# Segment one-hots and segment table of a small transformer kernel laid over all 128 partitions

## Chip, cores and metric

The kernel runs on 1 core of one Trainium2 chip. The metric is the device time of one execution in microseconds (us), less is better. Time before: 274.25 us, the median of 3 runs (273.88 to 275.31).

## What is computed

Token embedding with layer norm, one attention layer, one mixture-of-experts layer, for 16 sequences of 128 tokens with 256 features. The change touches the embedding alone, and of it the term `W_seg[seg]`:

```python
emb = W_word[src] + W_pos[:seq_len][None, :, :] + W_seg[seg]      # W_seg is 3 x 256
mu = jnp.mean(emb, axis=-1, keepdims=True)
var = jnp.mean(jnp.square(emb - mu), axis=-1, keepdims=True)
out = (emb - mu) * jax.lax.rsqrt(var + LN_EPS) * gamma + beta
...
h = tok(x, mask); h = h + attn(layernorm(h)); h = h + moe(layernorm(h))
```

## The kernel before, in words

The 16 sequences lie in `h` as 128 partitions (tokens) by 16 by 256, and are worked off in 8 pairs. Pair by pair the kernel does embedding and its layer norm (DVE, with the power -0.5 on POOL), normalises again for attention (ACT writes `xn`), transposes it (PE, L498), multiplies by `wq` (PE, L664), and goes on through scores, probabilities, values, projection (L635), routing and the scatter to the experts' rows. A second part walks 39 slots of the experts, a third gathers the results. The order on each engine is written out by hand, and engines meet only at semaphores.

Two ways lead to the segment embedding. Pairs 3 to 7 are gathered by POOL: indirect DMAs of words and of segments are added to the positions that SP has put into `h`. Pairs 0 to 2 (FIRST = 3) have the words gathered into `h` alone (`early_words`, L387), while PE makes position plus segment: `segment_rows` runs, for each of the 6 sequences, one matmul of the identity with `pos_rows` (L673) and one of the segment's one-hots with `seg_table` (L674) into the same bank. `add_segments` (L1030, DVE) then adds a pair's bank to `h`, and the statistics of the layer norm (L1017 to L1022) follow.

What PE needs for it comes so: SP sends `widx`, `pos_rows` (L312), the ids of the first 6 sequences, 768 numbers, to partitions 0 to 2 (`seg_ids`, L313), the table `w_seg`, 3 x 256, to partitions 0 to 2 of `y` (`seg_table`, L314), then `sidx`, `gam` (L316) and `bet` (L317). ACT's queue sends `cf`, `wq`, `cb`, `wp`, `bg`, `wg` at the same time. DVE compares the ids with the partition's number (L1005), which gives `seg_one_hot`; it waits for both of SP's transfers on `seg_rows_in`. PE starts with `zeros(4)` (L681), products of a blank tile that nothing reads, then waits for `seg_picked`, makes the 12 products for 6 sequences, and runs one more `zeros`. After that it waits for `xn` of pair 0.

Of the kernel before, what the change touches and what calls it, by code (L numbers as in the profile page):

```python
# [7 lines left out]
ALU = mybir.AluOpType  # L8
# [4 lines left out]
I32 = mybir.dt.int32  # L13
# [3 lines left out]
P = 128  # L17
SEQS = 16
# [16 lines left out]
SEGS, FIRST = 3, 3  # L35
# [21 lines left out]
C_ROW = C_CS + P  # L57
# [23 lines left out]
def attention_moe_program(nc, x_idx, seg_idx, w_word, w_pos, w_seg, gamma, beta, w_qkv, w_proj,  # L81
# [4 lines left out]
    with ExitStack() as ctx:  # L86
        def sb(name, shape, dt=F32):
            return ctx.enter_context(nc.sbuf_tensor(name, shape, dt))

        def sem(name):  # L90
            return ctx.enter_context(nc.semaphore(name))
# [5 lines left out]
        cf = sb("cf", [P, C_WIDTH])  # L97
# [7 lines left out]
        h = sb("h", [P, SEQS, D])  # L105
# [37 lines left out]
        y = sb("y", [P, 2, D])  # L143
# [50 lines left out]
        word_ids_in, seg_ids_in, seg_rows_in = sem("word_ids_in"), sem("seg_ids_in"), sem("seg_rows_in")  # L194
        pos_rows_in = sem("pos_rows_in")
        seg_picked, seg_product, segments_summed = sem("seg_picked"), sem("seg_product"), sem("segments_summed")
# [5 lines left out]
        half_ready, vz_ready, filled, blank_ready = sem("half_ready"), sem("vz_ready"), sem("filled"), sem("blank_ready")  # L202
# [41 lines left out]
        def bc(ap, n, axis):  # L244

            ap = ap.unsqueeze(axis)
            shape = list(ap.shape)
            shape[axis] = n
            return ap.broadcast_to(shape)
# [11 lines left out]
        prob_f = prob.rearrange("p a g n -> p (a g n)")  # L261
        b1_f, b2_f = biases[:, 0, :], biases[:, 1, :]
        visits = [prob_f.rearrange("p (t d) -> p t d", d=D), later]
        early = 2 * FIRST * P
        seg_ids, seg_one_hot = prob_f[0:SEGS, 0:early].bitcast(I32), prob_f[0:SEGS, early:2 * early]
        seg_table, pos_rows = y[0:SEGS, 0, :], h[:, SEQS - 1, :]


        def bank(n):
# [21 lines left out]
        def write_padding(eng, first, end):  # L291

            eng.wait_ge(pad_row_ready, 1)
            _, ends = nc.values_load_multi_w_load_instructions(
                pad_row[0:1, first:end], engines=[eng.engine], min_val=0, max_val=EXPERTS * CAP - P,
                skip_runtime_bounds_check_because="an expert has between none and all of the tokens")
            for at in ends:
                eng.dma_start(x_rows[bass.ds(at, P), :], pad_rows[:]).then_inc(padding_written, 16)
# [4 lines left out]
        @block.sync  # L303
        def _(sp):
            sp.dma_start(widx[:], x_idx).then_inc(word_ids_in, 16)


            def positions(n):
                a, b = POS[n]
                sp.dma_start(h[:, a:b, :], bc(w_pos, b - a, 1)).then_inc(positions_in[n], 16)  # L310

            sp.dma_start(pos_rows, w_pos).then_inc(pos_rows_in, 16)  # L312
            sp.dma_start(seg_ids, seg_rows.partition_broadcast(SEGS)).then_inc(seg_rows_in, 16)  # L313
            sp.dma_start(seg_table, w_seg).then_inc(seg_rows_in, 16)  # L314
            sp.dma_start(sidx[:], seg_idx).then_inc(seg_ids_in, 16)
            sp.dma_start(gam[:], gamma.partition_broadcast(P)).then_inc(norms_in, 16)  # L316
            sp.dma_start(bet[:], beta.partition_broadcast(P)).then_inc(norms_in, 16)  # L317
            for t in range(2 * FIRST - 2):
                sp.wait_ge(words_added[t], 16)
            for n in range(len(POS)):  # L320
                if POS[n][1] == SEQS:
                    sp.wait_ge(seg_product, FIRST)
                positions(n)

            for dst, src, done, landed in ((w1_lo, w1, w1_in, (words_added[5], words_added[7])),
                                           (w2_lo, w2, w2_in, (segments_added[7], segments_added[9]))):
                for k in range(KC):
                    sp.wait_ge(landed[k], 16)
                    sp.dma_start(dst[:, k, :].bitcast(F32).rearrange("p (e d) -> p e d", e=EXPERTS),
                                 src.rearrange("e (k p) d -> k p e d", p=P)[k]).then_inc(done, 16)  # L330
            sp.wait_ge(segments_added[11], 16)
            sp.dma_start(b1_f, b1.rearrange("e d -> (e d)").partition_broadcast(P)).then_inc(biases_in, 16)
            sp.dma_start(b2_f, b2.rearrange("e d -> (e d)").partition_broadcast(P)).then_inc(biases_in, 16)
            sp.wait_ge(filled, 4)
            sp.dma_start(x_rows[EXPERTS * CAP:, :].rearrange("(n p) c -> p n c", p=P),
                         bc(pad_rows[:], SPARE, 1)).then_inc(padding_written, 16)
            write_padding(sp, 0, 4)
            sp.wait_ge(table_steps, TABLE_STEPS)

            def slot_at(s):  # L340
                return sp.value_load(slot_row[0:1, bass.ds(s, 1)], min_val=0, max_val=EXPERTS * CAP + (SPARE - 1) * P)

            def load_slot(row, n):
                sp.dma_start(slot_x[:, n, :], x_rows[bass.ds(row, P), :]).then_inc(slot_in[n], 16)

            def next_slot(s, n):
                row = slot_at(s)
                sp.wait_ge(slot_transposed, s - XBUF + 1)
                sp.wait_ge(to_row_ready, s - XBUF + 1)
                load_slot(row, n)  # L350

            first_rows = [slot_at(s) for s in range(XBUF)]
            sp.wait_ge(padding_written, 16 * (EXPERTS + 1))
            for n in range(RBUF):
                sp.wait_ge(rows_sent[n], 16 * 2 * TOPK * (PAIRS // RBUF))
            for s in range(XBUF):
                load_slot(first_rows[s], s)
            whole = SLOTS - SLOTS % XBUF
            with sp.Fori(XBUF, whole, XBUF) as s:
                for n in range(XBUF):  # L360
                    next_slot(s + n, n)
            for s in range(whole, SLOTS):
                next_slot(s, s % XBUF)


            sp.wait_ge(ring_steps, RING_STEPS)
            sent = [sp.value_load(ring_wait[0:1, c:c + 1], min_val=16, max_val=16 * RINGS) for c in range(2 * YBUF)]

            def wait_for_slots(k):

                for n in range(YBUF):
                    sp.wait_ge(slot_sent[n], sent[k * YBUF + n])

            back = y_rows.rearrange("(t p k) d -> k p t d", k=TOPK, p=P)
            wait_for_slots(0)
            n = SEQS // VISIT_DMAS
            for c in range(VISIT_DMAS):
                sp.dma_start(visits[0][:, n * c:n * (c + 1), :], back[0][:, n * c:n * (c + 1), :]).then_inc(first_visits_in[c], 16)
            wait_for_slots(1)
            for c in range(PAIRS):  # L380
                sp.dma_start(visits[1][:, 2 * c:2 * c + 2, :], back[1][:, 2 * c:2 * c + 2, :]).then_inc(second_visits_in[c], 16)
# [608 lines left out]
        def _(dve):  # L990
            V = nc.vector

            V.memset(blank[:], 0.0).then_inc(blank_ready, 1)  # L993
            V.memset(half[:], -0.5).then_inc(half_ready, 1)
            V.memset(tiny[:], 1e-30).then_inc(tiny_ready, 1)
            V.memset(seen[:], 0.0).then_inc(seen_ready, 1)
# [5 lines left out]
            V.memset(vz_v[:, :, :, :, HD:HD + 1], 1.0).then_inc(vz_ready, 1)  # L1002
            dve.wait_ge(seg_rows_in, 32)
            dve.wait_ge(table_in, 16)
            V.tensor_scalar(seg_one_hot, seg_ids, cf[0:SEGS, C_ROW:C_ROW + 1], None, ALU.is_equal).then_inc(seg_picked, 1)  # L1005

            def low_weights(parts, c, high):

# [416 lines left out]
```

## Time and profile before

| what | before |
|---|---|
| median of 3 runs | 274.25 us (273.88 to 275.31) |
| the profiled execution's own time | 270.21 us |
| its span | 268.4 us |
| mean granted TensorE clock | 0.97 |
| busy: PE / DVE / ACT / POOL | 88% / 79% / 48% / 47% |

The span is the time from the first to the last instruction of the profiled execution; its own time is 1.8 us longer. Shares are of the span. Names in rows are those of the program (`ps` is PSUM, `prob` holds the segment ids and one-hots in the first microseconds, `y` the segment table, `h` also `pos_rows`). One matmul of fp32 data in the program is two records of a matmul and two of a weight load in the trace.

### The profile page before, as it was taken

How to read it: one execution, taken by the hardware profiler on the slowest of the kernel's cores; microseconds unless marked ns; L12 is line 12 of the kernel's file. 1: busy time of each engine (PE TensorE's matmuls, PEld its weight loads, DVE VectorE, ACT ScalarE, POOL GpSimd, SP SyncE). 2: the span in 40 equal slices, each digit the busy share in tenths (PEclk: the TensorE clock that was granted, in tenths of full speed). 3: DMA queues.
4: the chain of work that ended last, by engine and by line, in shares of the span. 5: the costliest groups of instructions: out<-in, count | busy, mean ns of one | idle time of the engine just before them, and what ended most of it. 6: DMA issues, size and time to landing. Idle time of an engine off the chain costs nothing.

```text
span 268.4 us, 6012 instructions
## 1 busy us (share of the span) xinstructions
PE 235.2 (88%) x1474; PEld 159.4 (59%) x1482; DVE 212.0 (79%) x719; ACT 129.0 (48%) x263; POOL 125.6 (47%) x125
## 2 busy tenths in 40 slices
PE   7979979999999999999799899699999999999000
PEld 3433526464656465755456444499999999998000
DVE  2597768988999999959736779588788888888594
ACT  1022686888787968877663300234343333442000
POOL 4355565565668761606062573025445454545200
PEclk9999999999999999999999999999999999999855
DMA  6547555636943320201020237244445545541998
GB/s 202 189 155 197 167 105 141 163 75 182 313 77 98 46 75 4 79 0 60 22 79 7 74 115 201 79 118 110 131 126 151 130 111 124 156 130 45 281 364 302
DMA packets 28505, 34.79 MB, mean 130 GB/s; under 512 B 3828, under 2 KB 25977, under 8 KB 28220
## 3 DMA queue, kind: packets, MB, share of 16 engines
q1 hardware_dynamic: 17900, 18.83, 24.7%
q0 software_dynamic: 6576, 11.84, 16.6%
q10 hardware_dynamic: 4000, 3.77, 4.2%
q8 instruction: 14, 0.23, 0.4%
q14 instruction: 15, 0.12, 0.2%
HBM read 21.92 MB, written 13.42 MB: 132 GB/s over the span
## 4 chain that ended last, share of the span: by engine, by line
PE 37%; issue 26%; POOL 18%; DMA 8%; DVE 5%; ACT 3%; SPq 1%; DVEq 0%; POOLq 0%
POOL x_rows L441 10%; PE ps L488 6%; PE ps L489 6%; PE ps L490 6%; POOL h L387 5%; PE ps L664 4%; DMA qst<-x_rows 3%; POOL rstd L414 3%; PE ps L752 3%; DVE h L1362 3%; DMA prob<-y_rows 2%; PE ps L773 2%; PE ps L542 2%; PE ps L559 2%; DMA x_rows<-rows,dest 2%
## 5 line engine op out<-in xcount | busy, mean ns | idle before, releaser
L470 POOL DMA_INDIRECT y_rows<-yd,to_row x39 | 38.4, 984 | 48.2 <-DVE yd L1355 46.9
L441 POOL DMA_INDIRECT x_rows<-rows,dest x32 | 31.5, 983 | 32.2 <-DVE dest L1211 24.4
L830 ACT ACTIVATE prob<-ps,rn 128x512 f32<-128x512 f32 x64 | 38.7, 687 | 8.9 <-remote 8.2
L817 ACT ACTIVATE xT_hi<-ps 128x256 fp32r<-128x256 f32 x39 | 15.0, 385 | 40.9 <-PE ps L752 40.9
L681 PE MATMUL ps<-blank 128*128 128x512 f32 x64 | 32.5, 644 | 1.4 <-DVE blank L993 1.4
L488 PE MATMUL ps<-w_hi,xT_hi 128*128 x78 | 25.4, 326 | 0.6 <-ACT xT_hi L817 0.6
L488 PE MATMUL ps<-w_hi,yT_hi 128*128 x78 | 25.1, 322 | 0.1
L965 ACT ACTIVATE yT_hi<-ps 128x256 fp32r<-128x256 f32 x39 | 15.0, 386 | 21.1 <-PE ps L773 20.6
L1314 DVE TENSOR_TENSOR xT_lo<-ps,xT_hi 128x256 fp32r<-128x256 f32 x39 | 16.6, 425 | 10.7 <-ACT xT_hi L817 10.0
L414 POOL TENSOR_TENSOR rstd<-var_e,half 128x2 f32<-128x2 f32 x16 | 12.2, 764 | 27.3 <-DVE var_e L1022 27.2
L387 POOL DMA_INDIRECT h<-w_word,widx x16 | 21.9, 1369 | 6.6 <-issue 3.7
L664 PE MATMUL ps<-wq,xT 128*128 128x384 f32 x64 | 22.0, 487 | 0.8 <-ACT xT L817 0.8
L489 PE MATMUL ps<-w_lo,xT_hi 128*128 x78 | 22.0, 282 | 0.0
L490 PE MATMUL ps<-w_hi,xT_lo 128*128 x78 | 22.0, 282 | 0.0
L490 PE MATMUL ps<-w_hi,yT_lo 128*128 x78 | 22.0, 281 | 0.0
L489 PE MATMUL ps<-w_lo,yT_hi 128*128 x78 | 21.9, 281 | 0.0
L681 PEld LDWEIGHTS ps<-blank 128*128 128x128 f32 x64 | 12.2, 205 | 13.2 <-issue 11.5
L1017 DVE BATCH_NORM_STATS2 bn<-h 128x6 f32<-128x256 f32 x48 | 18.0, 417 | 0.4
L542 PE MATMUL ps<-qT,kT 32*128 32x512 f32 x128 | 18.3, 640 | 0.0
L1346 DVE SCALAR_TENSOR_TENSOR yT_lo<-ps,yT_hi 128x256 fp32r<-128x256 f32 x39 | 16.6, 424 | 1.4
L387 POOL DMA_INDIRECT h<-w_seg,sidx x10 | 16.3, 1626 | 3.0 <-issue 1.8
L752 PE MATMUL ps<-cf,qst 128*128 128x128 f32 x78 | 15.4, 279 | 2.3 <-DMA qst<-x_rows 2.2
(139 smaller groups left out, 559.9 us busy)
## 6 DMA issues: line engine op xcount, KB each, us to landing
qst<-x_rows SPq DMA_DIRECT2D x39, 129.0 KB, 2.4
w_lo<-w SPq DMA_DIRECT2D x4, 1024.0 KB, 5.7
biases<-b SPq DMA_DIRECT2D x2, 1024.0 KB, 7.2
prob<-y_rows SPq DMA_DIRECT2D x4, 512.0 KB, 5.7
later<-y_rows SPq DMA_DIRECT2D x8, 256.0 KB, 7.1
out<-h ACTq DMA_DIRECT2D x8, 256.0 KB, 3.1
h<-w_pos SPq DMA_DIRECT2D x2, 512.0 KB, 3.6
x_rows<-pad_rows SPq DMA_DIRECT2D x1, 903.0 KB, 13.7
```

The costliest lines, as they stand in the source:

```text
L387: nc.gpsimd.indirect_dma_start(out=h[:, t, :], out_offset=None, in_=table, in_offset=bass.IndirectOffsetOnAxis(ap=idx[:, t:t + 1], axis=0) ...
L414: nc.gpsimd.tensor_tensor(out_ap, in_ap, half[:, 0:2], ALU.pow).then_inc(done, 1)
L441: nc.gpsimd.indirect_dma_start(out=x_rows, out_offset=bass.IndirectOffsetOnAxis(ap=dest[:, t, k:k + 1], axis=0), in_=rows[:, t % (2 * RBUF ...
L470: nc.gpsimd.indirect_dma_start(out=y_rows, out_offset=bass.IndirectOffsetOnAxis(ap=to_row[:, t:t + 1], axis=0), in_=slot_y[:, n, :], in_of ...
L488: nc.tensor.matmul(out_ap, ah, bh, start=k == 0, stop=False)
L489: nc.tensor.matmul(out_ap, ah, bl, start=False, stop=False)
L490: last = nc.tensor.matmul(out_ap, al, bh, start=False, stop=k == n - 1)
L542: nc.tensor.matmul(bank(S_BANK + g), kT[r, a, :], qT[r, a, :], start=True, stop=False)
L664: last = nc.tensor.matmul(ps[:, QKV_BANK + a, 0:QKV], xT[:, k, a, :], wq[:, k, :], start=(k == 0), stop=(k == KC - 1))
L681: nc.tensor.matmul(bank(ZERO_BANK), blank[:, 0:P], blank[:], start=True, stop=True)
L752: last = nc.tensor.transpose(ps[:, SX + b, k * P:(k + 1) * P], slot_x[:, n, k * P:(k + 1) * P], ident)
L830: nc.scalar.activation(prob[:, a, g, :], bank(S_BANK + g), ACT.Exp, scale=rn[:, p % 2, c:c + 1]).then_inc(probs_ready[a], 1)
```

## The change

The ids go to all 128 partitions instead of 3, the one-hots are made on all 128 (those of partitions 3 to 127 come out zero, as no id is that large), and the table lies over 128 partitions, with zeros below its three rows. DVE writes these zeros in one more memset, and SP waits for it before it sends `w_seg`. The products at L674 (L675 after) then contract over 128 rows instead of 3. Nothing else is changed, and no instruction changes its place.

```diff
-        seg_ids, seg_one_hot = prob_f[0:SEGS, 0:early].bitcast(I32), prob_f[0:SEGS, early:2 * early]
-        seg_table, pos_rows = y[0:SEGS, 0, :], h[:, SEQS - 1, :]
+        seg_ids, seg_one_hot = prob_f[:, 0:early].bitcast(I32), prob_f[:, early:2 * early]
+        seg_table, pos_rows = y[:, 0, :], h[:, SEQS - 1, :]
...
-            sp.dma_start(seg_ids, seg_rows.partition_broadcast(SEGS)).then_inc(seg_rows_in, 16)
-            sp.dma_start(seg_table, w_seg).then_inc(seg_rows_in, 16)
+            sp.dma_start(seg_ids, seg_rows.partition_broadcast(P)).then_inc(seg_rows_in, 16)
+            sp.wait_ge(blank_ready, 2)
+            sp.dma_start(seg_table[0:SEGS, :], w_seg).then_inc(seg_rows_in, 16)
...
             V.memset(blank[:], 0.0).then_inc(blank_ready, 1)
+            V.memset(seg_table, 0.0).then_inc(blank_ready, 1)
...
-            V.tensor_scalar(seg_one_hot, seg_ids, cf[0:SEGS, C_ROW:C_ROW + 1], None, ALU.is_equal).then_inc(seg_picked, 1)
+            V.tensor_scalar(seg_one_hot, seg_ids, cf[:, C_ROW:C_ROW + 1], None, ALU.is_equal).then_inc(seg_picked, 1)
```

## Rows read from the trace of the kernel before

**Rows 1.** The page: span, and the granted clock in 40 slices.
```profile
span 268.4 us, 6012 instructions
...
PEclk9999999999999999999999999999999999999855
```

**Rows 2.** Chain of waits, 0 to 24 us: start us, us, what.
```profile
12.13 0.89 POOL rstd L414
...
16.17 1.10 ACT xn L846 x2
```

**Rows 3.** Timeline, 0 to 25 us: start, length, engine, instruction, idle before it.
```profile
0.88 0.48 DVE L993 MEMSET blank<- 128x512 f32 x1 [0.88 <-PEq L1419]
...
1.42 6.26 PE L681 MATMUL ps<-blank 128*128 128x512 f32 x8 [1.42 <-DVE blank L993]
...
1.64 0.35 SPq L313 DMA_DIRECT2D prob<-seg_rows  x1
...
1.94 0.27 DVE L998 MEMSET pad_rows<- 128x256 f32 x1
2.03 0.24 SPq L314 DMA_DIRECT2D y<-w_seg  x1
...
3.22 0.43 SPq L317 DMA_DIRECT2D bet<-beta  x1
...
6.48 0.84 DVE L1005 TENSOR_SCALAR prob<-prob,cf 3x768 f32<-3x768 int32 x1 [4.07 <-DMA y<-w_seg]
...
7.52 0.62 PE L673 MATMUL ps<-h,cf 128*128 128x256 f32 x2
...
8.07 0.69 PE L674 MATMUL ps<-y,prob 3*128 3x256 f32 x2
...
10.15 0.69 DVE L1030 TENSOR_TENSOR h<-h,ps 128x512 f32<-128x512 f32 x1 [2.83 <-PE ps L674]
...
11.96 0.88 DVE L1048 SCALAR_TENSOR_TENSOR h<-h,mv,gam 128x256 f32<-128x256 f32 x2
...
14.96 1.13 PE L681 MATMUL ps<-blank 128*128 128x512 f32 x2
...
17.32 0.66 PE L498 MATMUL ps<-cf,xn 128*128 128x128 f32 x4 [1.23 <-ACT xn L846]
...
21.41 2.74 PE L681 MATMUL ps<-blank 128*128 128x512 f32 x6
```

**Rows 4.** Stretches: us, busy PE, PEld, DVE, ACT, POOL, granted clock, DMA share, GB/s.
```profile
3.00:4.00 1.00, 1.00 (x2) 0.34 (x1) 0.00 (x0) 0.00 (x0) 0.69 (x1) 1.00 0.98 308
4.00:5.00 1.00, 1.00 (x3) 0.34 (x2) 0.00 (x0) 0.00 (x0) 0.69 (x2) 1.00 1.05 376
5.00:6.00 1.00, 1.00 (x3) 0.48 (x2) 0.00 (x0) 0.00 (x0) 0.69 (x1) 1.00 0.98 308
...
16.00:17.00 1.00, 0.08 (x1) 0.00 (x0) 1.00 (x5) 0.83 (x2) 0.88 (x1) 1.00 0.61 202
```

**Rows 5.** DMA issues, 0 to 9 us: KB, us from issue to landing.
```profile
wq<-w_qkv ACTq DMA_DIRECT2D x1, 384.0 KB, 4.3
...
bet<-beta SPq DMA_DIRECT2D x1, 128.0 KB, 5.9
```

**Rows 6.** DMA issues, 10 to 15 us.
```profile
h<-w_pos SPq DMA_DIRECT2D x1, 512.0 KB, 3.8
h<-w_pos SPq DMA_DIRECT2D x1, 256.0 KB, 2.7
```

**Rows 7.** Line L387 (word gathers), 4.5 to 5.5 us.
```profile
L387 POOL DMA_INDIRECT h<-w_word,widx x1: 963/963/963, 4.7 to 4.7; - x1
...
DMA to landing us min/median/max: 5.0/5.0/5.0
```

**Rows 8.** Chain of waits, 0 to 60 us.
```profile
49.73 1.92 PE ps L635 x8
...
57.24 2.58 PE ps L664 x8
```

## Prediction

> **What bounds the kernel now.** I read the page first: the span is 268.4 us and the granted clock stands at 9 or more tenths in all but the last three slices [rows 1], so whatever the change does, it does it in the first microseconds, where the segment products stand, and the question is whether the rest of the program moves with them. The chain of waits answers that. It runs from POOL's first power at 12.13 us to ACT's `xn` at 16.17 [rows 2], and PE had been idle for 1.23 us when `xn` let it start the transposes at 17.32 [rows 3]. So until 17 us PE does not set the pace; DVE's line of statistics does. And that line begins at L1030 at 10.15 us, after 2.83 us of idle time that PE's product L674 ended. The products in turn wait for the one-hots: DVE was idle for 4.07 us until the transfer of `w_seg` let L1005 start at 6.48. The path is thus: SP's two transfers land (6.48), L1005 (0.84 us), PE's first four products (7.52 on), L1030 (10.15), then everything. There is no loose joint behind it: each step up to `xn` waits for the one before, and pair 0 feeds all later stages. I take a shift of L1030 to be a shift of the end by as much.
>
> **The change, part by part.** Times below are against the profiled execution, whose own time is 270.21 us; that is 4.04 us under the median of 274.25. I add the sum to the median, since no step here depends on what makes the two differ.
>
> *The memset of 128 x 256.* An equal one, L998, took 0.27 us [rows 3]. It stands behind the memset of `blank`, which ends at 0.88 + 0.48 = 1.36 us, so the table is zero at about 1.6 us. PE waits for the first count of that semaphore alone and starts as before. DVE's other memsets end 0.27 us later, near 2.7 us, in front of an idle time of 4.07 us: nothing. SP waits for it after it has issued the ids at 1.64 to 1.99 us, and sends `w_seg` at 2.03: the wait is over when it gets there. Nothing either; `sidx`, `gam` and `bet` are queued behind it on SP, and stay where they are. If DVE started late by 0.4 us the cover would be gone, and `w_seg` would go out as much later.
>
> *The ids to 128 partitions.* 9 KB become 384 KB, 375 KB more (384,000 bytes) on SP's queue, ahead of `w_seg`. These fall into 3 to 6 us, where the DMA engines are busy for 0.98 to 1.05 of the time at 308 to 376 GB/s, mean 331 [rows 4]. There is no room, so the bytes cost their time: 384,000 / 331 = 1.16 us at the mean, 384,000 / 376 = 1.02 at the best stretch. A quiet queue says the same: from 256 to 512 KB the landing went from 2.7 to 3.8 us [rows 6], 1.1 us for 256 KB. Bounds: below, 0, if the ids used time in which the queue now waits (`wq` with the same 384 KB landed 4.3 us after its issue [rows 5], and 1.64 + 4.3 = 5.9 us is before 6.48); above, 2.4 us, if ACT's queue, which has `cb` and `wp` waiting, takes half of the engines' time while the ids go through (384,000 / 165). I take 1.0, by the 376 GB/s row, as the ids come in pieces of 3 KB. `w_seg` lands at about 7.5 us.
>
> *L1005 on 128 partitions.* It takes the same 768 elements of each partition, and partitions work side by side: DVE's memset takes 0.48 us for 128 x 512, and 0.84 us for 3 x 768 is already the price per column. 0; at most some hundredths.
>
> *The products.* Seen from the timeline, the first two products start at 7.52 and 8.07 us [rows 3]; from 8.07 to the last `zeros` at 14.96 there are 11 of them, so (14.96 - 8.07) / 11 = 0.626 us each, for two records. The same size without a change of rows is L635, 128 rows by 256 columns: 8 records in 1.92 us, 0.48 for two [rows 8]. L664 with 384 columns takes 2.58 us for 8 [rows 8], 0.645 for two, or 0.215 for each 128 columns, so 256 columns alone are 0.43: in L635 the weight loads cost 0.05 per product, in the segment products 0.20. What differs is that 3 rows and 128 rows alternate. I take it that with 128 rows everywhere each product falls to 0.48, a gain of 0.145. L1030 needs the first four products: 4 x 0.145 = 0.58 us. The other eight (1.16 us) end in front of PE's idle 1.23 us and give nothing. Bounds: 0 and 0.58 on the path.
>
> A rule of the Trainium skill speaks against this term: by its page TensorE: Matmul & The Clock Gate (The mechanism) a weight load overlaps a running matmul only where the two use different row groups, and 128 rows leave no group free. By that rule the full-height products would gain nothing, and the sum would be +1.0. L635, whose loads have 128 rows too, shows 0.05 us per product for them [rows 8], so the trace does not agree here. The Trainium skill's page TensorEngine Tiling (Key Properties) also says that a change of the tiling mode drains the engine; the 0.20 us per product where 3 and 128 rows alternate agrees with it.
>
> *What else waits at L1030.* The word gathers of pair 0: the second was issued at 4.73 us and landed 5.0 us later, at 9.7 [rows 7]. That is 0.4 us before L1030; the added bytes can push it to 9.7 + 1.0 = 10.7 at most. `bet` lands at 3.22 + 5.9 = 9.1 us [rows 5] and is wanted at 11.96: +1.0 is covered.
>
> *Sum.* L1005 at 7.5, L1005's end at 8.3, the products from 8.5, four of them 1.92 us, L1030 at 8.5 + 1.92 + 0.13 = 10.55 by PE and up to 10.7 by the gather, against 10.15. Net +1.0 - 0.58 = +0.4, and with half a chance for the gather +0.5 us. That is 270.7 for the profiled execution and **274.7 us** for the median, 0.2% slower, which a measurement of this kernel can't tell from no change (its limit is about 0.5%, 1.37 us).
>
> **The rivals.**
> - *The products don't get faster* (the row-group rule above, or a price that lies with the one-hots). For: the trace has no product of alternating, equal heights. Against: L635. +1.0 us, 275.25: within the limit. Chance 0.17.
> - *The ids are hidden.* For: `wq`'s 4.3 us. Then L1030 moves forward until the gather at 9.7 stops it: -0.4 us, 273.85, within the limit. Against: a DMA share of 1 from 3 to 6 us. Chance 0.07.
> - *Slower: the ids share the engines with ACT's queue and hold back `w_seg`.* `w_seg` is three rows, but it stands behind 384 KB on SP's queue. At half rate it lands 2.4 us later, at 8.9 us; less 0.58 that is +1.8 us: 276.05 us, 0.66% slower. It decides from the point where L1005 starts after 6.48 + 1.37 + 0.58 = 8.4 us. For: `bet`, 128 KB, took 5.9 us to land [rows 5]. Against: `cb` and `wp` are only 480 KB, and a full half is an upper bound. It would bring a second harm: PE's first `zeros` end at 7.68 us, and its gap would grow past the 1.23 us before 17.32, which left the granted clock at 1.00 [rows 3, 4]. The first eight blank records took 6.26 us, 0.78 each, where six later ones took 2.74, 0.46 each [rows 3]: the first ones ran at the lower level of 1.2 GHz, though the granted clock reads 1.00 there, and a fall back to it would stretch the products to at least twice 0.43, some 0.9 us each. Chance 0.13.
> - *Faster: all 12 products count.* 12 x 0.145 = 1.74 us, if PE's end and not `xn` set the start of attention and the ids were hidden besides: 272.5 us, 0.63% faster. Against: the 1.23 us of idle time, and the DMA share. Chance 0.09, with anything else that makes it faster.
>
> **How the numbers follow.** My forecast has 0.54, the rivals 0.17, 0.07, 0.13 and 0.09. Same is 0.54 + 0.17 + 0.07 = 0.78, slower 0.13, faster 0.09. The range reaches from 273.1 us (hidden ids, and 0.7 us for the scatter of a median of three) to 276.4 us (half rate, and 0.35 us for the scatter); it leaves out the faster rival and the clock's fall.
>
> **What would show each step.** In the profile of the changed kernel: L1005, now L1007, has 128x768 and still takes 0.84 us, but starts near 7.5 us, with `w_seg` as what ended the wait; the products start 0.48 us apart; L1030, now L1032, starts at 10.5 to 10.7 us; PE's granted clock stays at 1.00. The 384 KB of ids would land at about 7 us. Wrong would be: L1007 at 6.5 us (the ids were hidden) or after 8.4 us; products still 0.63 us apart; a time beyond the shift of L1032 by over 0.5 us either way, which would mean that the start does not carry through to the end.

## The result and the profile after

| what | before | changed |
|---|---|---|
| median of all runs | 274.06 us (20 runs, 269.68 to 276.93) | 274.35 us (20 runs, 271.88 to 276.85) |
| ratio, changed to before | | 1.0079, 95% interval 1.0041 to 1.0117 |
| the profiled execution's own time | 270.21 us | 275.23 us |
| its span | 268.4 us | 273.4 us |
| mean granted clock in it | 0.970 | 0.952 |

The ratio takes only runs within 1.5% of a kernel's own fastest, which are 8 of the 20 before and 19 of the 20 after, so it sets the best runs of one against nearly all of the other; the medians here and below are over all runs. By them the change moved the time by +0.3 us, 0.1%; by the ratio the changed kernel is 0.8% slower, and the interval leaves out 1. The forecast was 274.7. That the two profiles are 5 us apart is the part to be explained.

Timeline of the changed kernel, first 25 us; it answers to [rows 3]. Lines are one higher than before from L314 on, and two from L995 on (L1005 is L1007, L1030 is L1032, L673 and L674 are L674 and L675, L498 is L499).

```profile
1.37 0.27 DVE L995 MEMSET y<- 128x256 f32 x1
...
1.42 5.32 PE L682 MATMUL ps<-blank 128*128 128x512 f32 x8 [1.42 <-DVE blank L994]
...
2.11 0.35 SPq L315 DMA_DIRECT2D y<-w_seg  x1
...
8.18 0.62 DVE L1007 TENSOR_SCALAR prob<-prob,cf 128x768 f32<-128x768 int32 x1 [5.50 <-DMA y<-w_seg]
...
8.95 0.67 PE L674 MATMUL ps<-h,cf 128*128 128x256 f32 x2 [2.21 <-DVE prob L1007]
...
9.46 0.59 PE L675 MATMUL ps<-y,prob 128*128 128x256 f32 x2
...
9.89 0.59 PE L674 MATMUL ps<-h,cf 128*128 128x256 f32 x2
...
11.87 0.69 DVE L1032 TENSOR_TENSOR h<-h,ps 128x512 f32<-128x512 f32 x1 [3.07 <-DMA h<-w_word,widx]
...
14.21 1.02 PE L682 MATMUL ps<-blank 128*128 128x512 f32 x2
...
19.03 1.11 PE L499 MATMUL ps<-cf,xn 128*128 128x128 f32 x4 [3.80 <-ACT xn L847]
```

The memset and SP's wait cost next to nothing, as `w_seg` goes out at 2.11 in place of 2.03. L1007 starts 1.70 us later than L1005 did. The products now start 0.43 us apart, and the filler ends at 15.23 in place of 16.09. L1032 starts 1.72 us later, and it is the word gather that ends its wait. `xn` follows by as much, so PE's idle time before L499 grows from 1.23 to 3.80 us.

Stretches of the changed kernel, columns as in [rows 4]:

```profile
17.00:18.00 1.00, 0.00 (x0) 0.00 (x0) 0.79 (x3) 0.12 (x1) 0.82 (x2) 1.00 0.77 263
18.00:19.00 1.00, 0.00 (x0) 0.00 (x0) 0.97 (x6) 0.97 (x2) 0.84 (x1) 0.69 0.07 25
19.00:20.00 1.00, 0.97 (x4) 0.71 (x4) 0.78 (x3) 0.00 (x0) 0.88 (x1) 0.50 0.35 98
20.00:25.00 5.00, 4.22 (x8) 2.30 (x8) 2.58 (x8) 0.60 (x1) 2.43 (x3) 0.50 0.65 200
25.00:26.00 1.00, 1.00 (x4) 0.61 (x3) 0.00 (x0) 0.11 (x1) 1.00 (x1) 0.90 0.82 154
...
175.00:178.00 3.00, 2.50 (x12) 2.27 (x13) 1.21 (x4) 0.57 (x3) 0.00 (x0) 0.56 0.12 36
```

The granted clock fell to the lower level, 1.2 GHz, while PE stood idle, stayed there until shortly after 25 us, and fell once more at 175. The chain of waits shows what the first fall cost. Of the kernel before:

```profile
18.75 2.83 PE ps L664 x8
...
41.20 1.07 PE ps L542 x8
```

Of the changed kernel:

```profile
20.92 4.95 PE ps L665 x8
...
45.47 1.07 PE ps L543 x8
```

The queries, keys and values of pair 0 started 2.17 us later and took 4.95 us in place of 2.83, so they ended 4.29 us later; at the scores of a later pair, 41.20 against 45.47 us, the lag is 4.27. So nothing is made up for on the way, and the second fall at 175 us brings it to 5.0. Of these 5 us, 1.7 are the late start and 2.6 what the fall near 18 us costs; the 0.7 left came after 175 us, and I put them down to the second fall.

### The profile page after: what moved, and what is told of

Same layout as the page of the kernel before. It is cut to its first block, busy times and chain, and to the rows that moved or that the text cites. A ratio compares the mean times of both kernels' runs of the same rounds, so it can differ in the third digit from the quotient of the medians.

```text
span 273.4 us, 6021 instructions
## 1 busy us (share of the span) xinstructions
PE 237.4 (87%) x1482; PEld 163.0 (60%) x1482; DVE 212.1 (78%) x720; ACT 128.8 (47%) x263; POOL 126.6 (46%) x125
## 4 chain that ended last, share of the span: by engine, by line
PE 42%; issue 25%; POOL 18%; DMA 6%; DVE 5%; ACT 3%; SPq 1%; DVEq 0%; POOLq 0%
POOL x_rows L442 10%; PE ps L489 7%; PE ps L490 7%; PE ps L491 7%; PE ps L665 5%; POOL h L388 4%; PE ps L753 4%; POOL rstd L415 3%; PE ps L774 3%; DMA prob<-y_rows 2%; DVE h L1364 2%; PE ps L543 2%; PE ps L560 2%; PE ps L545 2%; DMA x_rows<-rows,dest 2%
## 5 line engine op out<-in xcount | busy, mean ns | idle before, releaser
L442 POOL DMA_INDIRECT x_rows<-rows,dest x32 | 32.5, 1015 | 32.2 <-DVE dest L1213 24.4
L682 PE MATMUL ps<-blank 128*128 128x512 f32 x64 | 31.5, 627 | 1.4 <-DVE blank L994 1.4
L489 PE MATMUL ps<-w_hi,xT_hi 128*128 x78 | 26.1, 335 | 0.5 <-ACT xT_hi L818 0.5
L665 PE MATMUL ps<-wq,xT 128*128 128x384 f32 x64 | 24.2, 525 | 0.8 <-ACT xT L818 0.8
L1337 DVE TENSOR_TENSOR y<-ps,biases 128x256 f32<-128x256 f32 x39 | 16.3, 418 | 2.4 <-PE ps L491 2.1
L665 PEld LDWEIGHTS ps<-wq,xT 128*128 128x128 f32 x64 | 12.7, 208 | 8.7 <-issue 1.8
```

The source lines that it names most:

```text
L442: nc.gpsimd.indirect_dma_start(out=x_rows, out_offset=bass.IndirectOffsetOnAxis(ap=dest[:, t, k:k + 1], axis=0), in_=rows[:, t % (2 * RBUF ...
L489: nc.tensor.matmul(out_ap, ah, bh, start=k == 0, stop=False)
L665: last = nc.tensor.matmul(ps[:, QKV_BANK + a, 0:QKV], xT[:, k, a, :], wq[:, k, :], start=(k == 0), stop=(k == KC - 1))
L682: nc.tensor.matmul(bank(ZERO_BANK), blank[:, 0:P], blank[:], start=True, stop=True)
```

## The experiments

My theory after this reading: the late ids delay the start, the shorter products leave a hole in front of `xn`, and the clock falls in it. The rivals were the transfer alone, the height alone, and another hole. There are four sets of runs, each on a chip of its own, in which the kernels were run in alternation with the kernel before; only medians of one set stand side by side without more. The ratio is to the kernel before of the same set, and is made as in the section on the result. The last column counts runs with a mean granted clock under 0.95; in the best executions, with no fall ahead of the end, it is 0.97.

| kernel | ids to | rows of the products | blank products behind | median, us | range, us | ratio, 95% interval | clock under 0.95 |
|---|---|---|---|---|---|---|---|
| set 1: before | 3 | 3 | 1 | 274.91 | 270.04 to 277.50 |  | 20 of 35 |
| t1_ids_wide_products_3 | 128 | 3 | 1 | 276.54 | 271.29 to 279.69 | 1.0046 (0.9972 to 1.0121) | 10 of 12 |
| h1_height_alone | 3 | 128 | 1 | 273.91 | 272.90 to 275.62 | 1.0077 (1.0041 to 1.0114) | 7 of 12 |
| f1_change_with_filler | 128 | 128 | 5 | 272.44 | 270.77 to 273.43 | 1.0015 (0.9983 to 1.0046) | 0 of 12 |
| b1_before_with_filler | 3 | 3 | 2 | 274.22 | 270.12 to 278.49 | 0.9999 (0.9945 to 1.0053) | 6 of 12 |
| set 2: before | 3 | 3 | 1 | 274.61 | 270.20 to 277.31 |  | 18 of 29 |
| a1_change_again | 128 | 128 | 1 | 274.89 | 272.48 to 279.25 | 1.0031 (0.9994 to 1.0067) | 8 of 12 |
| h2_height_with_filler | 3 | 128 | 5 | 271.38 | 270.41 to 272.32 | 0.9960 (0.9923 to 0.9998) | 0 of 12 |
| k64_half_height_filler | 3 | 64 | 2 | 271.97 | 269.89 to 273.49 | 0.9921 (0.9884 to 0.9959) | 0 of 12 |
| m1_also_filler_at_170 | 3 | 128 | 5, and 14 for 12 at 160 us | 270.40 | 270.15 to 270.77 | 0.9876 (0.9828 to 0.9924) | 0 of 6 |
| set 3: before | 3 | 3 | 1 | 275.10 | 270.00 to 276.62 |  | 16 of 29 |
| k3_rows_filler | 3 | 3 | 2 | 272.68 | 270.43 to 276.08 | 1.0028 (0.9982 to 1.0074) | 3 of 12 |
| k32_rows_filler | 3 | 32 | 2 | 271.41 | 269.39 to 277.33 | 0.9971 (0.9923 to 1.0018) | 3 of 12 |
| f2_change_filler_again | 128 | 128 | 5 | 272.50 | 271.40 to 273.53 | 1.0041 (1.0008 to 1.0074) | 0 of 12 |
| set 4: before | 3 | 3 | 1 | 272.88 | 270.10 to 275.57 |  | 6 of 17 |
| m3_change_both_fillers | 128 | 128 | 5, and 14 for 12 | 271.73 | 270.97 to 273.43 | 1.0005 (0.9972 to 1.0037) | 0 of 12 |

### The transfer alone

```diff
...
-            sp.dma_start(seg_ids, seg_rows.partition_broadcast(SEGS)).then_inc(seg_rows_in, 16)
+            sp.dma_start(seg_ids, seg_rows.partition_broadcast(P)).then_inc(seg_rows_in, 16)
...
```

This is against the kernel before. The one-hots are made from partitions 0 to 2 of the ids; all else is as before.

> The ids go to 128 partitions, the products stay on 3 rows. Gap theory (the late ids shift the start by 1.7 us, and the short full-height products leave PE idle for so long before xn that the granted clock falls): L1005 starts at 8.2 us and L1030 at 11.8, but the products still take 0.63 us each and with the filler last until 17.6 us, so PE waits for xn for about 1.5 us and the granted clock stays at 1.00 in the first 30 us; pair 0's L664 takes 2.8 us; in all +1.7 us over the kernel before. Rival (the transfer does all of it, clock included): the clock falls here too, L664 takes 4.6 us or more, +4 us in the profile.

Timeline, and stretches, of this kernel:

```profile
7.63 0.61 DVE L1005 TENSOR_SCALAR prob<-prob,cf 3x768 f32<-3x768 int32 x1 [5.21 <-DMA y<-w_seg]
...
11.07 0.69 DVE L1030 TENSOR_TENSOR h<-h,ps 128x512 f32<-128x512 f32 x1 [2.83 <-DMA h<-w_word,widx]
...
12.74 0.69 PE L674 MATMUL ps<-y,prob 3*128 3x256 f32 x2
...
14.04 1.22 PE L674 MATMUL ps<-y,prob 3*128 3x256 f32 x2
...
15.19 1.22 PE L673 MATMUL ps<-h,cf 128*128 128x256 f32 x2
...
21.19 2.82 PE L664 MATMUL ps<-wq,xT 128*128 128x384 f32 x8 [0.78 <-ACT xT L817]
```
```profile
13.00:14.00 1.00, 1.00 (x4) 0.33 (x3) 0.77 (x3) 0.00 (x0) 0.89 (x1) 0.95 0.89 255
14.00:15.00 1.00, 1.00 (x3) 0.50 (x2) 0.96 (x3) 0.00 (x0) 0.88 (x1) 0.50 1.08 355
```

Neither expectation came true as a whole. The clock did fall, but not in a hole: it fell near 14 us, in the middle of the products, with PE at work, and the products went from 0.63 to 1.15 us apart (the pair of records that took 0.69 us takes 1.22). It was back at its upper level by 21 us, so L664 took 2.82 us, as the gap theory has it and not its rival; yet the profiled run, 275.36 us, is 5.2 us over the profiled run of before, and the rival had said 4. Part of my theory falls with this: among products of 3 rows the clock can fall without any gap. The median is 1.6 us over the kernel before. That is near the size of the late start, but the clock is low in 10 of 12 runs against 20 of 35, so it is not the late start alone that these 1.6 us hold.

### The height alone

Against the changed kernel:

```diff
-        seg_ids, seg_one_hot = prob_f[:, 0:early].bitcast(I32), prob_f[:, early:2 * early]
+        seg_ids, seg_one_hot = prob_f[0:SEGS, 0:early].bitcast(I32), prob_f[:, early:2 * early]
...
-            sp.dma_start(seg_ids, seg_rows.partition_broadcast(P)).then_inc(seg_rows_in, 16)
+            sp.dma_start(seg_ids, seg_rows.partition_broadcast(SEGS)).then_inc(seg_rows_in, 16)
...
+            V.memset(seg_one_hot, 0.0).then_inc(blank_ready, 1)
+            dve.wait_ge(blank_ready, 3)
             dve.wait_ge(seg_rows_in, 32)
...
-            V.tensor_scalar(seg_one_hot, seg_ids, cf[:, C_ROW:C_ROW + 1], None, ALU.is_equal).then_inc(seg_picked, 1)
+            V.tensor_scalar(seg_one_hot[0:SEGS, :], seg_ids, cf[0:SEGS, C_ROW:C_ROW + 1], None, ALU.is_equal).then_inc(seg_picked, 1)
```

> The ids go to 3 partitions as before; DVE zeroes the one-hots of the other partitions beforehand; the products have 128 rows. Gap theory: L1005's successor starts at 6.5 us, the products take 0.43 us each and end near 12.7, the filler near 13.7; L1030's successor starts at 9.75 us (the word gather ends its wait), xn is ready near 16.9: PE is idle for 3.1 us, and the granted clock falls to the lower level before pair 0's queries, keys and values, which then take 4.6 us or more in place of 2.8: slower than before by about 2 us although it starts 0.4 us earlier. Rival (height is harmless, the transfer is all): the clock stays at 1.00 and the time is 0.4 us under before.

Timeline and stretches of this kernel:

```profile
6.30 0.61 DVE L1009 TENSOR_SCALAR prob<-prob,cf 3x768 f32<-3x768 int32 x1 [2.82 <-DMA y<-w_seg]
...
12.31 1.02 PE L682 MATMUL ps<-blank 128*128 128x512 f32 x2
...
17.29 1.12 PE L499 MATMUL ps<-cf,xn 128*128 128x128 f32 x4 [3.95 <-ACT xn L847]
...
19.18 4.50 PE L665 MATMUL ps<-wq,xT 128*128 128x384 f32 x8 [0.78 <-ACT xT L818]
```
```profile
15.00:16.00 1.00, 0.00 (x0) 0.00 (x0) 0.79 (x3) 0.00 (x0) 0.72 (x1) 0.87 0.97 324
16.00:22.00 6.00, 3.93 (x9) 2.35 (x10) 4.58 (x16) 1.69 (x3) 3.37 (x4) 0.50 0.40 117
```

The hole is there without the transfer, 3.95 us, and the clock falls in it, as the gap theory expects: L665 takes 4.50 us. But the median is not 2 us over the kernel before; it is 1.0 us under it, which 12 runs don't tell from no change. Against the best runs of before it is slower, as expected: its fastest run is 272.90 us against 270.04, and the ratio is 1.0077. No run is as fast as the fastest of before, none as slow as its slowest. So the kernel before must be losing time as well, in runs that its one profile did not show.

### The filler

```diff
             for p in range(FIRST):
                 segment_rows(p)
-            zeros(1)
+            zeros(5)
```

This, too, is against the changed kernel.

> The changed kernel with 5 blank products behind the segment products in place of 1 (4 x 0.86 = 3.4 us more of PE). Gap theory: PE's idle time before xn falls from 3.8 to about 0.4 us, the granted clock stays at 1.00 in the first 30 us, pair 0's queries, keys and values take 2.8 us, and of the 5.0 us of the profiled pair some 2.6 come back: only the shift of 1.7 us is left at the start. Rival (the fall comes from the 2.2 us gap ahead of the products): the clock falls all the same.

With it the changed kernel never has a mean clock under 0.955; L665 takes 2.82 us again. The start is later than in the kernel before, but by less than the expected 1.7 us: L1032 stands at 10.82 against 10.15 us, and L665 at 19.64 against 18.75.

```profile
7.83 0.74 DVE L1007 TENSOR_SCALAR prob<-prob,cf 128x768 f32<-128x768 int32 x1 [5.14 <-DMA y<-w_seg]
...
8.72 0.67 PE L674 MATMUL ps<-h,cf 128*128 128x256 f32 x2 [1.95 <-DVE prob L1007]
...
10.82 0.69 DVE L1032 TENSOR_TENSOR h<-h,ps 128x512 f32<-128x512 f32 x1 [2.25 <-PE ps L675]
...
13.97 4.45 PE L682 MATMUL ps<-blank 128*128 128x512 f32 x10
...
18.26 0.60 PE L499 MATMUL ps<-cf,xn 128*128 128x128 f32 x4
...
19.64 2.82 PE L665 MATMUL ps<-wq,xT 128*128 128x384 f32 x8 [0.78 <-ACT xT L818]
```

L499 starts some 0.3 us after `xn` is ready, so the filler is a little long. Even so the median is 272.44 against 274.91 of the kernel before in the same set, and its slowest run, 273.43, is faster than 20 of the 35 runs of before. What four blank products bring is fewer runs at a low clock, and no better best run: by the ratio, 1.0015, this kernel and the one before are the same. The changed kernel without them had 5 of 20 runs under 0.95 in the first measurement and 8 of 12 later (a1), with them 0 of 12 here and 0 of 12 in f2. The rival, the hole ahead of the products, is out: that hole is still there (1.95 us in this profile), and no fall comes of it.

The same filler, one product of it, in the kernel before:

> The kernel before with 2 blank products behind the segment products in place of 1; its gap of 1.23 us shrinks to 0.4 us. Both theories: no fall of the clock at the start in either, the time within 0.3 us of before. If before's runs fall now and then at this place, this one is faster on average.

Stretches of this kernel:

```profile
13.00:14.00 1.00, 1.00 (x5) 0.58 (x4) 0.96 (x3) 0.00 (x0) 0.80 (x1) 1.00 0.96 336
14.00:15.00 1.00, 1.00 (x4) 0.50 (x3) 0.96 (x5) 0.00 (x0) 0.39 (x1) 0.87 0.46 132
15.00:16.00 1.00, 1.00 (x3) 0.47 (x2) 0.79 (x4) 0.45 (x1) 0.82 (x2) 0.50 0.48 156
```

The clock fell near 14.8 us, some 0.4 us behind the end of the last 3-row product and with PE busy all through. "No fall at the start" missed. The median of 274.22 is 0.7 us under before, with runs from 270.12 to 278.49, which 12 runs can't tell from no change. So one product of filler does not mend the kernel before, and in this profile the fall had no hole ahead of it.

### Height with filler, and how much height

> Full-height products, ids on 3 partitions as before, 5 blank products behind the segment products in place of 1. Theory (a: full height lifts TensorE's activity, so that the clock no longer falls during or after the products; b: the late ids cost 1.6 us; c: the gap behind the shorter products lets the clock fall, and filler mends it): no fall before 160 us in the profile, L1034 near 10.1 us, and the median of all runs about 1.6 us under the changed kernel with filler (272.4), near 270.8, against some 274.5 for the kernel before. Rival (filler alone explains the fast runs): the same 272.4.

It came out at 271.38, with no run over 272.32, against 274.61 of before; by the ratio, which is the harsher measure here, 0.9960. In its profile the granted clock is 1.00 in the first 30 us and from 160 to 180. The expectation was 270.8, and L1034 near 10.1 us; it stands at 10.44, where the word gather ended its wait.

The next three take the same tiles and 2 blank products, and differ in one number:

```diff
-                    last = nc.tensor.matmul(o, seg_one_hot[:, t * P:(t + 1) * P], seg_table, start=False, stop=True)
+                    last = nc.tensor.matmul(o, seg_one_hot[0:64, t * P:(t + 1) * P], seg_table[0:64, :], start=False, stop=True)
```

> As the height alone, but the products of the one-hots take 64 rows in place of 128, with 2 blank products behind. Theory by the pace (any other height than 128 breaks the overlap of loads): the products stay 0.63 us apart and the falls of the clock near 14 us return in part of the runs, median near 274. Rival (only heights of 32 rows or less are slow): 0.43 us apart and no fall.

> As the run with 64 rows, to the letter, but for the products of the one-hots, which take 3 rows. Theory (the low height itself lets the granted clock fall during or soon after the products, whatever the pace and the gap): medians near the kernel before, 274 to 275, mean clocks down to 0.93, and over 2 us slower than the 272.0 of 64 rows. Rival (the zeroed tiles or the filler made the 64-row kernel fast): about 272, like it.

> The same with 32 rows, of which 29 hold zeros. Theory (the rows of the array in use count, zeros or not, and 3 and 32 rows use the same part of it): like 3 rows, 274 to 275. Rival (what counts is the share of rows that the instruction names): between 3 and 64 rows, near 273.

Timelines, of 64 rows, then 32, then 3:

```profile
7.55 0.70 PE L675 MATMUL ps<-y,prob 64*128 64x256 f32 x2
8.17 0.70 PE L674 MATMUL ps<-h,cf 128*128 128x256 f32 x2
8.80 0.70 PE L675 MATMUL ps<-y,prob 64*128 64x256 f32 x2
```
```profile
8.02 0.69 PE L675 MATMUL ps<-y,prob 32*128 32x256 f32 x2
8.64 0.70 PE L674 MATMUL ps<-h,cf 128*128 128x256 f32 x2
9.27 0.69 PE L675 MATMUL ps<-y,prob 32*128 32x256 f32 x2
```
```profile
7.88 0.69 PE L675 MATMUL ps<-y,prob 3*128 3x256 f32 x2
8.51 0.70 PE L674 MATMUL ps<-h,cf 128*128 128x256 f32 x2
9.14 0.69 PE L675 MATMUL ps<-y,prob 3*128 3x256 f32 x2
```

With 64 rows, as with 32 and 3, products start 0.63 us apart, so each of these heights, beside 128, costs the 0.2 us; that half of the first theory is right. Its other half is not: at the same slow pace, 64 rows had no low clock in 12 runs. With 3 rows 3 of 12 had one, with 32 rows 3 of 12, and together with the same order of products in b1 it is 12 of 36 against 0 of 12. These come from three sets, but in the sets of 64 and of 3 and 32 rows the kernel before had nearly the same share, 18 and 16 of 29. The kernels with 128 rows and 5 blank products have 0 of 54 in all. PE's idle time ahead of L499 is 0.37 us in the profiles with 3 rows, with 32 rows and of h2, and 1.21 us in that with 64, so a shorter hole is not what the better ones share. The runs at 276.08 and 277.33 us have no like with 64 rows. But k3's median is 272.68, not the 274 to 275 that I expected, and k32's 271.41 lies under that of 64 rows; 12 runs don't tell medians apart where a few runs in 12 carry the loss. That the clock falls during or behind low products is seen in two profiles (t1, b1), and not in those of k3, k32 and the kernel before; that their height is the cause rests on the counts and is likely, not shown. Where between 32 and 64 rows it stops, and whether the share is really less with the filler of 2, stays open.

### The change again, and the price of the late ids

> The changed kernel, unchanged, beside the others on one chip, as a base. The gap theory expects a gap of about 3.8 us before xn and a fall of the clock at 15 to 19 us again, the ids landing near 7.9 us, and a median of all runs within 1 us of the kernel before.

> The changed kernel with 5 blank products again, beside the rows of the same call, for the price of the late ids alone: against the 271.4 of the full height with ids on 3 partitions and the same filler, this one should be 1.0 to 1.6 us slower, at 272.4 to 273, with L1007 starting between 7.6 and 8.5 us; 2 us or so faster than the kernel before.

Of the first, a1:

```profile
18.57 0.65 PE L499 MATMUL ps<-cf,xn 128*128 128x128 f32 x4 [2.99 <-ACT xn L847]
...
20.00 4.42 PE L665 MATMUL ps<-wq,xT 128*128 128x384 f32 x8 [0.78 <-ACT xT L818]
```

The changed kernel's gap ahead of L499 is 2.99 us in this profile, shorter than the 3.8 expected. The clock fell near 19.8 us, behind L499, and L665 takes 4.42 us, at the lower level once more. The median is 0.3 us over the kernel before, as in the first measurement. L1007 started at 8.54 us, later than expected. With filler it is at 272.50, against 272.44 the first time; with the ids on 3 partitions and the same filler it is 271.38. By these medians the late ids cost 1.1 us; they are of different sets, in which the kernel before stood at 275.10, 274.91 and 274.61.

```diff
-            zeros(12)
+            zeros(14)
```

> As the height with filler, and 14 blank products in place of 12 ahead of the slots, where PE stands idle for 1.7 to 3.2 us near 170 us in all profiles and the clock fell in five of six. Theory: the fall near 172 to 175 us goes or is seen less often, 1 us or so under the kernel with one filler only. Rival: the transposes and short waits behind the gap let the clock fall anyway, or the longer filler delays the first slot: no gain, or up to 0.5 us slower.

> The changed kernel with 5 blank products behind the segment products and 14 ahead of the slots: the last place of a fall of the clock is covered too, so what is left against the kernel with full height, ids on 3 partitions and both fillers (270.4) is the price of the late ids alone. Theory (a start that comes later is carried to the end): 1.4 to 2.0 us more, 271.8 to 272.4, all runs within 1 us of each other, the mean clock at 0.965 or more in all. Rival (half of it is made up for on the way): 270.9 to 271.3.

The first, with ids on 3 partitions, is the fastest and steadiest kernel of the study: 270.40 us, 1.0 us under h2 in the same set as expected, all six runs within 0.62 us, mean clock 0.967 or more; against the kernel before the ratio is 0.9876, and by medians it is 1.5%. Stretches of it:

```profile
0.00:30.00 30.00, 26.71 (x90) 14.46 (x91) 19.91 (x66) 6.70 (x13) 13.72 (x18) 1.00 0.62 184
160.00:180.00 20.00, 18.47 (x88) 11.69 (x87) 14.76 (x41) 3.47 (x10) 5.17 (x5) 1.00 0.54 130
```

The second has the changed kernel's transfer: 271.73, 1.3 us more, a little under the 1.4 to 2.0 expected. Its clock is not wholly free of falls: its runs are 2.5 us apart where I expected 1, one of them, the profiled and slowest, has a mean clock of 0.960, and in it the clock fell near 175 us. So some of the 1.3 us may be that, and as much may lie between the two sets, where the kernel before stood at 272.88 and 274.61 us.

## Why the prediction came out as it did

**The sum.** Forecast +0.5 us and no measurable change, range 273.1 to 276.4; measured +0.3 us, 274.35. The number is right and the sum behind it is not: it is made of other terms, and that they come to the same is luck. By medians in one set the late ids alone are +1.6 us and the height alone -1.0 us; the sum of +0.6 is near the +0.3 seen twice, but the 12 runs behind each spread over 8.4 and 2.7 us, so this may be chance too. By the ratio, which looks at the best runs of before, the change costs 0.8%, more than the 0.5% that I took for the limit of what can be told. And one of my signs of being wrong did come: the two profiled times lie 5.0 us apart, where L1032 had moved by 1.7.

**The ids.** I took +1.0 us for the landing of `w_seg`. L1005 or its successor started at 7.63 to 8.54 us (mean 8.12) in the six profiles with wide ids, and at 5.78 to 6.48 (mean 6.13) in eight with narrow ones: +2.0. This term was mis-sized, inside its bounds of 0 and 2.4 (384,000 / 165 is 2.3), and close to the half-rate case that I held for an upper bound; a1's 8.54 us is past the 8.4 where I let that rival decide. Sharing with ACT's queue fits it: `cb` landed 6.3 us after its issue instead of 4.8, and `wp` 7.1 instead of 5.4. L1005 itself, which I took to be equal at 0.84 us, took 0.61 to 0.74 in all the other profiles, so the 0.84 was the one profiled execution's. DMA issues from 0 to 9 us (KB, us to landing), of the kernel before and then of the changed one:

```profile
wp<-w_proj ACTq DMA_DIRECT2D x1, 256.0 KB, 5.4
...
cb<-consts_bf ACTq DMA_DIRECT2D x1, 224.0 KB, 4.8
```

```profile
wp<-w_proj ACTq DMA_DIRECT2D x1, 256.0 KB, 7.1
...
cb<-consts_bf ACTq DMA_DIRECT2D x1, 224.0 KB, 6.3
```

**The products.** I took a gain of 0.145 us each, from 0.626 to 0.48; it is 0.626 to 0.43, 0.20 each: the weight loads are hidden wholly. On the path to L1030 the 0.58 us were nearly right: from the first product to L1030 or L1032 it was 2.63 us before (7.52 to 10.15), and 2.10 in a1, f1 and m3, 0.53 less. The rule of the Trainium skill that weight loads overlap a running product only where the row groups differ (TensorE: Matmul & The Clock Gate, The mechanism) does not hold for these full-height products. The same section of the Trainium skill also has loads into a background weight buffer run ahead of a product; which buffer these loads used, no trace here shows. With the Trainium skill's rule on a change of tiling mode (TensorEngine Tiling, Key Properties) the 0.63 us at 3, 32 and 64 rows beside 128 agree.

**What waits at L1030.** The gather was named and bounded at 10.7 us. It ended the wait in the changed kernel's profile, at 11.87, and not in a1's, at 11.41. Over the profiles L1030 starts at 11.24 us on the mean with wide ids (six) and at 10.08 with narrow ones (eight): +1.16, against the +0.5 that I forecast. The kernels with filler end 1.1 and 1.3 us later, which agrees with a shift of L1030 being a shift of the end, as long as the clock stays up.

**"The other eight give nothing".** This step failed. They gave a longer hole: 1.23 us became 3.80, which I did not work out, and the clock falls in it or right behind it, for 2.6 us in the profile. I had looked for a hole ahead of the products, where none did harm.

**"No step here depends on what makes the two differ".** This is the step that mattered most. The profiled execution was 4.04 us under the median, at a mean clock of 0.97, and I set that aside. Over the 110 executions of the kernel before that ran beside the experiments, the 20 with a mean clock of 0.965 or more took 270.7 us on average, the 30 under 0.94 took 276.3, and 60 of 110 were under 0.95. The profile showed one of the best; most have a lower clock and take longer. No profile of the kernel before with an early fall was taken, so where its falls lie is not seen; that part of them comes at the 3-row products is argued from t1 and b1, which have the same products and fell there. What the height gains by this is likely, as 0 of 54 runs with full height and filler were under 0.95, but the 1.0 us of the height alone do not show it. Such a gain could not be seen in a trace without a fall.

**The rivals.** The transfer at half rate came near in its landing, not in its result. "The ids are hidden" and "all 12 products count" did not happen. None of my cases had a fall behind the products, or a gain from fewer falls.

## What to carry to other kernels

When a profile's own time lies well off the median, find out what the other executions do before costing a change against it; here the list of times with their mean clocks held the answer. Work that PE is given in a stretch where it otherwise waits also keeps its clock up (the changed kernel had 13 of 32 runs under 0.95 without filler, 0 of 24 with it), so an edit that shortens it moves idle time, and the new gap has to be priced like any wait. Products that alternate between 3 and 128 rows start 0.63 us apart here, those of equal height 0.43. So give narrow products the height of their neighbours if zeros are cheap, but zero the tiles with a memset on an idle engine, and don't send the bytes: with filler that is 271.4 us here in place of 272.5.

## What was not expected of the hardware

The granted clock fell with PE busy in every microsecond, during and right behind products of 3 rows alternating with 128: near 13.9 us in t1 and 14.8 us in b1. In the profiles with 64 or 128 rows no fall came ahead of the gap, nor in three others with 3 or 32 rows (before, k3, k32). And a transfer of 384 KB cost the queue's next small one 2.0 us, twice what 376 GB/s make of its bytes.
